# A layer of experts, Mamba and experts again: the order of ScalarE's and TensorE's work in a Mamba turn, and where the second routing begins

### Which function is being tuned?

```
x = x + 0.5 * ffn(layernorm(x))      # x is (4, 1024, 256), float32
x = x + mamba_block(layernorm(x))    # which itself adds its input
x = x + 0.5 * ffn(layernorm(x))

def ffn(x):                          # 8 experts, 2 chosen for each token
    top_vals, top_idx = top_k(x @ router_w.T, 2)
    top_w = softmax(top_vals)
    y_e = square(relu(x @ w1[e])) @ w2[e]
    return sum over the two chosen e of top_w * y_e

def mamba_block(x):                  # 512 channels in 64 heads of 8, state 16
    u = (normalised x * ln_w + ln_b) @ W_in
    z, xBC, dt = parts of u; dt = softplus(dt + dt_bias)
    xs, Bm, Cm = parts of silu(causal convolution of xBC over 4 tokens)
    h_t = h_(t-1) * exp(dt_t * A) + dt_t * x_t B_t;   y_t = h_t C_t + Dp * x_t
    g = y * silu(z)
    g = g * rsqrt(mean(g * g) + EPS) * rms_w
    return x + g @ W_out
```

### What was edited?

Three things are changed. In a Mamba turn, `sums` of step i + 1 stands in turn i behind `turned_gate` on TensorE and on ScalarE, where it stood at the start of turn i + 1, and `turned_norm` goes behind `project_out`. On ScalarE `finish` and a part cut out of `channels_bc` (`last_taps`) go ahead of `out_of_heads`; the four squares of the step sizes (`factors`) go behind `channels_bc`, each with its own semaphore increment; and `spread_c` goes ahead of `channels`. The routing functions become generators with two halts, and the Mamba lists of the engines call the second routing's first parts in their last two turns.

```diff
 def route_dve(dve, r):
             stats(0)
             stats(1)
+            yield
+            if r:
+                dve.wait_ge(S("m_intra"), NT)
             norm(0)
             for g in range(NG):
 ...
                 place_rows(g)
+                if g == 0:
+                    yield
                 if g:
                     weights_of(g - 1)
 def route_act(act, r):
                 ratio(g)
+                if g == 0:
+                    yield
 def route_pe(pe, r):
                 ranks(g)
+                if g == 0:
+                    if r:
+                        pe.wait_ge(S("xt"), 2 * g0 + pair(1, 1) + 1)
+                    yield
+                    if r:
+                        pe.wait_ge(S("m_GT"), NT)
+                        pe.wait_ge(S("m_x"), NT)
                 if g + 1 < NG:
                     logits(g + 1)
 def route_pool(pool, r):
             power_of(0)
             power_of(1)
+            yield
 ...
                 send(g)
+                if g == 0:
+                    yield
 def mamba_dve(dve, routing):
             def steps(k):
-                dve.wait_ge(S("m_e"), k + 1)
                 for n, (_, _, c) in enumerate(LOG1P):
+                    dve.wait_ge(S("m_e"), len(LOG1P) * k + n + 1)
 ...
                 if inside(i + 1):
                     conv(i + 1)
+                if i == NT - 1:
+                    next(routing)
                 if inside(i):
                     gate_in(i)
 ...
                     stepped(i + 1)
+                if i == NT - 1:
+                    next(routing)
 def mamba_pool(pool, routing):
                     add_choice(i + 3, 1)
+                if i == NT - 1:
+                    next(routing)
                 if inside(i):
                     add_turned(i)
+                if i == NT:
+                    next(routing)
                 if inside(i - 1):
                     add_out(i - 1)
 def mamba_act(act, routing):
 ...
+            def factors(k):
                 act.wait_ge(S("m_abs"), 2 * k + 2)
                 for n, (c, _, _) in enumerate(LOG1P):
-                    m = act.activation(sq[:, n * NH:(n + 1) * NH], e_[:, :], ACT.Square, scale=c, bias=centre[:, n:n + 1])
-                m.then_inc(S("m_e"), 1)
-
-            def channels_bc(k):
+                    act.activation(sq[:, n * NH:(n + 1) * NH], e_[:, :], ACT.Square, scale=c, bias=centre[:, n:n + 1])\
+                        .then_inc(S("m_e"), 1)
+
+            def last_taps(k):
                 p = k % 2
                 act.wait_ge(S("m_U"), k) if k else act.wait_ge(S("m_zeroed"), 1)
                 after(act, "m_Ub", k)
                 after(act, "m_tap", (k - 1) * NTAP)
                 act.activation(taps(p, 0, DC - 1), taps(1 - p, QT, DC - 1), ACT.Copy)
+
+            def channels_bc(k):
+                p = k % 2
                 act.wait_ge(S("m_bcp"), k + 1)
 ...
             for i in range(FIRST, LAST):
                 if inside(i):
-                    sums(i)
                     skipped(i)
 ...
                     turned_gate(i - 1)
+                if inside(i + 1):
+                    sums(i + 1)
                 if inside(i):
                     gate_in(i)
                 if inside(i + 2):
                     shifted(i + 2)
                     normed(i + 2)
+                    last_taps(i + 2)
+                if inside(i - 1):
+                    finish(i - 1)
                 if inside(i):
                     out_of_heads(i)
                 if inside(i + 1):
 ...
                     steps(i + 2)
                     channels_bc(i + 2)
-                if inside(i - 1):
-                    finish(i - 1)
+                    factors(i + 2)
+                if inside(i + 1):
+                    spread_c(i + 1)
                 if inside(i + 2):
                     channels(i + 2)
                 if inside(i + 1):
-                    spread_c(i + 1)
                     turned_b(i + 1)
+                if i == NT - 1:
+                    next(routing)
 def mamba_pe(pe, routing):
             def sums(k):
                 after(pe, "m_ee", k)
-                if inside(k + 1):
-                    pe.wait_ge(S("m_v"), k + 2)
+                pe.wait_ge(S("m_v"), k + 1)
+                pe.wait_ge(S("m_xnT"), k + 1)
 ...
             def turned_norm(k):
                 pe.wait_ge(S("m_xn"), k + 1)
-                after(pe, "m_ee", k - 1)
+                after(pe, "m_ee", k)
 ...
             for i in range(FIRST, LAST):
                 if inside(i):
-                    sums(i)
                     inter(i)
 ...
                     turned_gate(i - 1)
+                if inside(i + 1):
+                    sums(i + 1)
+                if inside(i - 1):
+                    project_out(i - 1)
                 if inside(i + 2):
                     turned_norm(i + 2)
-                if inside(i - 1):
-                    project_out(i - 1)
                 if inside(i):
                     intra(i)
 ...
                     skipped(i + 1)
+                if i == NT - 1:
+                    next(routing)
 block (the same for all four engines):
         def _(act):
-            route_act(act, 0)
+            for _ in route_act(act, 0):
+                pass
             experts_act(act, 0)
-            mamba_act(act)
-            route_act(act, 1)
+            routing = route_act(act, 1)
+            mamba_act(act, routing)
+            for _ in routing:
+                pass
             experts_act(act, 1)
```

More of the change, by code:

```diff
@@ L814, in by_heads, with mamba_dve @@
             return R[:, :].rearrange("p (h t) -> p h t", t=QT)[:, :, g * TG:(g + 1) * TG]
-        def mamba_dve(dve):
+        def mamba_dve(dve, routing):
             dve.wait_ge(S("m_in"), 16 * 6)
@@ L986, in mamba_dve, with mamba_pool @@
                     stepped(i + 1)
-        def mamba_pool(pool):
+                if i == NT - 1:
+                    next(routing)
+        def mamba_pool(pool, routing):
             pool.wait_ge(S("m_in"), 16 * 6)
@@ L1084, in mamba_sync, with mamba_act @@
                     spread(i + 1)
-        def mamba_act(act):
+        def mamba_act(act, routing):
             act.wait_ge(S("m_in"), 16 * 6)
@@ L1244, in mamba_act, with mamba_pe @@
                 if inside(i + 1):
-                    spread_c(i + 1)
                     turned_b(i + 1)
-        def mamba_pe(pe):
+                if i == NT - 1:
+                    next(routing)
+        def mamba_pe(pe, routing):
             pe.wait_ge(S("m_in"), 16 * 6)
@@ L1459, in _ @@
         def _(pool):
-            route_pool(pool, 0)
+            for _ in route_pool(pool, 0):
+                pass
             experts_store(pool, 0)
-            mamba_pool(pool)
-            route_pool(pool, 1)
+            routing = route_pool(pool, 1)
+            mamba_pool(pool, routing)
+            for _ in routing:
+                pass
             experts_store(pool, 1)
@@ L1467, in _ @@
         def _(dve):
-            route_dve(dve, 0)
+            for _ in route_dve(dve, 0):
+                pass
             experts_dve(dve, 0)
-            mamba_dve(dve)
-            route_dve(dve, 1)
+            routing = route_dve(dve, 1)
+            mamba_dve(dve, routing)
+            for _ in routing:
+                pass
             experts_dve(dve, 1)
@@ L1476, in _ @@
         def _(pe):
-            route_pe(pe, 0)
+            for _ in route_pe(pe, 0):
+                pass
             experts_pe(pe, 0)
-            mamba_pe(pe)
-            route_pe(pe, 1)
+            routing = route_pe(pe, 1)
+            mamba_pe(pe, routing)
+            for _ in routing:
+                pass
             experts_pe(pe, 1)
```

### What did one profiled run look like?

One profiled execution on the slowest core, in us unless ns is written; L12 is line 12 of the kernel. 1 busy time (PEld: TensorE's weight loads), 2 busy tenths in 40 slices (PEclk: granted clock), 3 DMA queues, 4 the chain that ended last, 5 costly groups with the idle time before them and its releaser, 6 DMA issues.

```text
span 1243.4 us, 39924 instructions
## 1 busy us (share of the span) xinstructions
PE 964.6 (78%) x14296; PEld 824.2 (66%) x14296; DVE 917.6 (74%) x2881; ACT 701.8 (56%) x1708; POOL 526.0 (42%) x591
## 2 busy tenths in 40 slices
PE   3442799999568999899898999998565269999960
PEld 3441789898456777677676777776364259999860
DVE  4987466666458998899988999998487636666648
ACT  2332455565357887788787888876222136665530
POOL 2787233333323444444444444443258723333320
PEclk9999999999869999999999999999655579999995
DMA  9556344444335666666666666654312434444549
GB/s 235 183 187 209 77 102 96 101 100 100 107 67 103 116 120 112 114 116 117 117 117 118 116 113 116 118 91 88 58 63 90 133 76 101 103 101 96 100 113 357
DMA packets 193056, 147.49 MB, mean 119 GB/s; under 512 B 112544, under 2 KB 160672, under 8 KB 192736
## 3 DMA queue, kind: packets, MB, share of 16 engines
q0 software_dynamic: 40992, 70.23, 27.1%
q1 hardware_dynamic: 146112, 69.45, 23.5%
q10 hardware_dynamic: 5760, 5.26, 1.3%
HBM read 41.34 MB, written 51.35 MB: 75 GB/s over the span
## 4 chain that ended last, share of the span: by engine, by line
PE 24%; DVE 19%; SPq 18%; issue 14%; ACT 10%; DMA 8%; POOL 7%; DVEq 0%; ACTq 0%; POOLq 0%
SPq L619 10%; DVE cv L886 6%; POOL disp L568 6%; PE bank L683 5%; PE bank L669 5%; PE bank L1257 4%; SPq L621 4%; DVE arena L947 3%; DMA disp<-arena,sloti 3%; ACT cv L1181 2%; PE bank L1326 2%; SPq L602 2%; PE bank L1297 2%; DMA arena<-disp 2%; ACT sq L1159 1%
## 5 line engine op out<-in xcount | busy, mean ns | idle before, releaser
L669 PE MATMUL bank<-arena,weights 128*128 128x128 f16 x3408 | 218.9, 223 | 60.1 <-DMA arena<-disp 59.5
L628 POOL DMA_INDIRECT ychosen<-arena,didx x142 | 138.7, 977 | 270.7 <-DVE didx L734 240.5
L669 PEld LDWEIGHTS bank<-arena,weights 128*128 x3408 | 205.7, 99 | 67.5 <-issue 64.6
L742 DVE TENSOR_TENSOR arena<-arena 128x512 f32<-128x512 f32 x142 | 98.3, 692 | 156.0 <-ACT arena L704 155.8
L683 PE MATMUL bank<-weights,arena 128*128 x1704 | 208.6, 273 | 0.0
L704 ACT ACTIVATE arena<-bank 128x512 f32<-128x512 f32 x142 | 84.8, 597 | 191.6 <-PE bank L669 177.9
L683 PEld LDWEIGHTS bank<-weights,arena 128*128 128x128 f16 x1704 | 160.8, 98 | 16.3
L568 POOL DMA_INDIRECT disp<-arena,sloti x128 | 132.4, 1034 | 59.0 <-issue 34.9
L886 DVE SCALAR_TENSOR_TENSOR cv<-U,vec,cv 128x128 f32<-128x128 f32 x480 | 128.7, 345 | 0.0
L1028 POOL DMA_DIRECT2D yi<-turned_y x32 | 27.8, 868 | 188.0 <-DMA turned_y<-y 188.0
L747 DVE TENSOR_TENSOR arena<-arena 128x512 f16<-128x512 f32 x142 | 98.2, 692 | 5.2 <-DVE arena L742 0.4
(11 more groups left out here) (171 smaller groups left out, 2103.1 us busy)
## 6 DMA issues: line engine op xcount, KB each, us to landing
arena<-in_w SPq DMA_DIRECT2D x16, 512.0 KB, 4.9
yg<-ychosen SPq DMA_DIRECT2D x32, 256.0 KB, 2.8
X<-yg POOLq DMA_DIRECT2D x64, 128.0 KB, 3.9
arena<-dtx SPq DMA_DIRECT2D x128, 64.0 KB, 3.3
yi<-yc POOLq DMA_DIRECT2D x32, 256.0 KB, 4.1
turned_y<-y SPq DMA_DIRECT2D x128, 64.0 KB, 1.8
yi<-turned_y POOLq DMA_DIRECT2D x32, 256.0 KB, 4.1
arena<-ychosen SPq DMA_DIRECT2D x32, 256.0 KB, 5.3
```

Source lines behind the costliest of these rows:

```text
L628: pool.indirect_dma_start(ychosen, bass.IndirectOffsetOnAxis(ap=didx[:, t % NIDX:t % NIDX + 1], axis=0), ysb[t % YB][:, :], None).then_inc ...
L669: mm = pe.matmul(o, chunk(where, 2 * ("hl".index(w) * WN + c * HID + m * P), P), v, start=c == 0 and n_ == 0, stop=c == KD - 1 and n_ == 2)
L742: dve.tensor_tensor(hq[t % 2][:, :], hr[t % 2][:, :], hr[t % 2][:, :], ALU.mult).then_inc(S("hq"), 1)
```

### How fast was the old version?

| | us |
|---|---|
| median of three runs | 1243.62 |
| the profiled execution's own time | 1245.17 |
| its span in the profile | 1243.4 |
| TensorE / VectorE / ScalarE / GpSimd busy, over the span | 964.6 / 917.6 / 701.8 / 526.0 |
| the last turn's `turned_gate` on TensorE begins | 890.49 |
| the first tile of the second routing is sent | 911.07 |
| its last send is over | 999.09 |
| the first load of the second experts' stage is issued | 1002.14 |

### Did it help?

The edit saved 1.7% of the run time.

| | before, us | after, us |
|---|---|---|
| median of four runs | 1243.72 | 1222.24 (1220.71 to 1225.07) |
| the profiled execution's own time | 1245.17 | 1225.07 |
| its span in the profile | 1243.4 | 1223.3 |
| `silu` on VectorE, first to last of 32 turns | 362.2 to 865.0 | 366.4 to 862.2 |
| so one turn | 16.22 | 15.99 |

The ratio is 0.9828, with a 95% interval of 0.9805 to 0.9851: 21.5 us less.

A forecast was written before the change was run, and what follows sets the result against it. The prediction took TensorE and VectorE, both 92% busy, to bound the turns and GpSimd's sends the path after them; 1243.6 - 11 (turns) - 12 (passage) = 1220.6 us, called 1220, between 1209 and 1233.

The forecast's parts named there:

- 11 us from the turns: In the 32 Mamba turns of about 16 us: 0.35 us net a turn, 11 us in all.
- 12 us from the passage into the second routing: From the last turn to the second routing: the sends begin earlier, and about 12 us are left.
- TensorE and VectorE are both 92% busy, so neither can gain much.: In a Mamba turn: both engines are 92% busy, so neither can gain much.
- VectorE's wait of 0.46 us a turn for the exponentials goes: At `weighted`, opening VectorE's turn: sums taken a turn early have the exponentials ready, removing 0.46 us a turn.
- TensorE gains 0.31 us a turn ahead of `pairs` and 0.2 ahead of `inter`.: TensorE's waits: 0.31 us a turn for ScalarE's B and C copy, about 0.2 of 0.46 ahead of `inter`, go.
- `turned_norm` ahead of `intra` puts the tanh later: In the turn: results' copy and tanh come some 0.3 us later; VectorE's tanh wait, 0.32 us a turn, grows.
- The way to the other side: In the turns: ScalarE's longer list delays VectorE 0.9 us each, 29 us, for about 1250 us; slower had chance 0.04.
- The first send comes near 897 us instead of 911: In the passage: normalising begins near 882 instead of 898.87 us, so the first send comes near 897 us.
- The gate was forecast to wait 4 us for the routing: In the passage, on VectorE: the last gate now waits about 4 us for the slots.
- the slots came 9.4 us behind the first normalising, not 11: In the passage: normalising can begin near 882 us and the slots are there near 893 us.

### Why was the prediction right, and where a step of it was wrong?

The forecast was 1220 us, between 1209 and 1233, as the sum of 11 us from the turns and 12 us from the passage into the second routing. The kernel took 1222.24 us, 21.5 less than before. The causes are two. The second routing's first parts, done in the last two turns, let GpSimd's sends begin 17 us sooner behind the last turn; alone they took the kernel from 1242.3 to 1228.5 us. And ScalarE's `finish` and last taps, 0.7 us of work, moved out of the full stretch behind the tanh into its wait ahead of the results' copy; with these two calls alone moved the kernel took 1234.9 instead of 1243.7 us. The third part, the sums a turn early and with them `turned_norm` behind `project_out`, did not help: with ScalarE's new list and the sums in their old place the kernel took 1229.4 us, with both new 1235.8 us, both without the early routing.

**TensorE and VectorE are both 92% busy, so neither can gain much.** Right: a turn went from 16.22 to 15.99 us, and the shares stayed at 92%.

**VectorE's wait of 0.46 us a turn for the exponentials goes, since the sums are taken a turn early.** The wait went, to 0.12 us, but late sums were not its cause. In the kernel before, the sums were over 0.5 us before ScalarE began the exponentials `ee` in 23 of 25 turns; `ee` was late since it stood at the end of an unbroken row of ScalarE's calls. The wait went just as well with the sums left at the start of the turn and only ScalarE's list changed. With the sums early and ScalarE's old list it went too, but no time was won (1242.05 against 1242.30 us, ratio 0.9991): `cm`, which `inter` reads, still came late out of the same row, and TensorE stood 21.1 us ahead of `inter` in 25 turns, where it had been 11.4; ScalarE waited 28.4 us for `turned_norm` in that run as well. The Trainium skill states that ScalarE's, VectorE's and GpSimd's queues are strictly first in, first out (PSUM — Partial Sum Buffer, Engine vs sequencer instructions); by that rule whatever stands ahead of `ee` delays it, and the run with `finish` and the taps moved agrees.

**TensorE gains 0.31 us a turn ahead of `pairs` and 0.2 ahead of `inter`.** Both waits went (8.5 to 1.9 us and 11.4 to 0.0 us in 25 turns), but TensorE then stood 18.9 us ahead of `state`, waiting for VectorE. With only `finish` and the taps moved, the wait ahead of `pairs` stayed at 5.8 us and most of the gain was there, so that term bought little; the wait ahead of `inter` fell to 2.8 us in that run, and what it bought is not parted from the rest.

**`turned_norm` ahead of `intra` puts the tanh later; 0.35 us net a turn are left, 11 us in all.** This is the term that was mis-sized. The turns' order alone gave 6.5 us (ratio 0.9949, 0.9929 to 0.9969), and 0.23 us a turn in the trace. The direction was right: VectorE lost 0.34 us a turn of its wait for the exponentials, and its wait for the tanh rose by 0.09 us, from 8.1 to 10.3 us in 25 turns. What was missed is ScalarE's side: `turned_norm` behind `project_out` made ScalarE wait 28.3 us in 25 turns, 1.1 us each, ahead of its copy and so ahead of all of its list behind that, the tanh too. With ScalarE's new list alone the kernel took 1229.4 us against 1242.3; with `turned_norm` also behind `project_out`, the sums still in their old place, that wait was 33.2 us and the kernel took 1237.4 us against 1243.7, which is the ratio of the whole order, 0.9951 instead of 0.9902. So the place of `turned_norm`, which the early sums force (it writes into their bank and waits for `ee`), is the likely price: 6 us by the medians, but only 2.4 us in the turns of the two traces, and the two intervals overlap. Whether the early sums cost something of their own stays open, and the change with the sums put back but the early routing kept was not run.

**The way to the other side: ScalarE's longer list ahead of the tanh delays VectorE by 0.9 us a turn.** It did not. With that list alone VectorE's wait for the tanh was 7.5 us in the same stretch where it had been 8.1: the two calls fill time in which ScalarE waited for `intra` before.

**The first send comes near 897 us instead of 911, and about 12 us are left of the passage.** The mechanism held throughout: the sends are the path, and the distance from first to last send hardly moved (88.3 and 89.3 us). Measured from the last `silu`, the first send came after 29.1 us where it had been 46.1, and 16.0 us were left; the run with this part alone gave 13.8 us (ratio 0.9891, 0.9857 to 0.9924). Two sizes were too careful. The gate was forecast to wait 4 us for the routing; it began 25.3 us behind the last `silu` where it had been 24.7. And the slots came 9.4 us behind the first normalising, not 11, as they had in the kernel before.

So the forecast total was close partly because two misses met: 11 us for turns that gave about 7, and 12 us for a passage that gave 14 to 16.

### What carries over to other kernels?

A row that names what ended a wait names a call, not why that call was late: before moving it or its inputs, look at when its inputs were there, at what its engine did just ahead of it, and whether some of that work could stand in a wait of the same engine. Here 0.7 us of ScalarE's work moved into its own idle time won 8.7 us, and an early start of the late result's inputs, with the move of `turned_norm` that it forces and ScalarE's old list, won none. When an input is taken early, ask which call must now make room for it and who waits for that one. And a new stage's first group can be laid into the last turns' waits, if the chain that paces it (here the sends, 88 us) starts at its first item.

### What did the runs show of the hardware?

The same products of the first routing group ran 1.5 and 1.8 times as fast when they followed the turn's work. By the windows view, before (899 to 906 us) and after (877 to 883 and 883 to 891.3 us): the stretch and its length, the busy time of TensorE, its weight loads, VectorE, ScalarE and GpSimd, and behind these the granted clock, as a share of full speed, the DMA engines' busy share and the GB/s that they moved:

```profile
899.00:906.00 7.00, 6.29 (x29) 6.09 (x30) 5.27 (x25) 2.33 (x5) 2.15 (x2) 0.50 0.01 2
```

```profile
877.00:883.00 6.00, 5.06 (x140) 4.27 (x127) 5.69 (x25) 3.43 (x8) 1.54 (x2) 1.00 0.20 48
883.00:891.30 8.30, 3.14 (x24) 2.27 (x23) 6.71 (x34) 2.33 (x6) 3.04 (x6) 0.56 0.35 49
```

The eight transposes took 1.94 us before and 1.26 us after, the sixteen router products 3.58 and 1.95 us; with the early routing alone they took 1.26 and 1.95 us again. Before, TensorE had stood idle for 9.42 us ahead of the last `turned_gate` and for 3.64 us ahead of the transposes, and the granted clock was 0.50, the lower of its two levels, 1.2 GHz; after, the products came 0.88 us behind the last `intra`, at 1.00, 2.4 GHz. The Trainium skill gives the lower clock as that of an idle array (TensorE: Matmul & The Clock Gate, Part 1: The HAM clock gate); the trace agrees. The two groups of products are 2.3 us shorter in all; the slots came only 1.7 us sooner behind the first normalising (9.4 instead of 11.1 us), as VectorE, busy with the next group's normalising, took the router's results 0.45 us after they were there.
